# Piecewise exponentials and a 65-column value matmul in the causal attention of an eight-core kernel

**Profile.** How to read it: one execution, slowest core, us unless ns; L and a number is a source line. 1 busy time by engine, 2 the same in 40 slices (tenths; PEclk the granted TensorE clock), 3 DMA queues, 4 the chain that set the end, 5 groups by cost and what they waited for, 6 DMA issues and landing times.

```text
span 7375.2 us, 34710 instructions; the slowest of 8 cores (7338.1 to 7375.2 us)
## 1 busy us (share of the span) xinstructions
PE 2849.7 (39%) x8998; PEld 867.1 (12%) x8998; DVE 1975.2 (27%) x4263; ACT 1210.2 (16%) x1846; POOL 315.6 (4%) x358
## 2 busy tenths in 40 slices
PE   0034224224224221054445555344446555555521
PEld 0011001001001000021112111011112111111100
DVE  8852661661661661211100000212210000000021
ACT  0010110110110110011001111133323222222200
POOL 0000000000000000010101111000000000000000
PEclk9995556556556555577778777555567555555566
DMA  2212004004004004366666555200021000000024
GB/s 51 47 29 25 4 0 59 4 0 59 4 0 59 4 0 84 62 73 68 73 69 70 61 61 61 25 1 1 1 33 13 3 3 5 3 3 3 3 45 128
DMA packets 612560, 239.32 MB, mean 32 GB/s; under 512 B 511314, under 2 KB 598994, under 8 KB 612338
## 3 DMA queue, kind: packets, MB, share of 16 engines
q0 software_dynamic: 393760, 116.50, 15.7%
q1 hardware_dynamic: 218610, 120.60, 7.8%
HBM read 284.17 MB, written 25.17 MB: 42 GB/s over the span
## 4 chain that ended last, share of the span: by engine, by line
DMA 28%; PE 24%; DVE 24%; ACT 13%; issue 8%; DVEq 2%; SPq 0%; ACTq 0%; POOLq 0%
DMA wstq<-l_wqkvT 8%; ACT ptcol L2014 4%; PE PS L2033 3%; PE PS L2039 3%; PE PS L2010 3%; PE PS L762 3%; DMA maskb<-masksf 3%; DMA wst<-l_wd 3%; DVE csre L910 2%; DVE csim L913 2%; DMA wgu<-l_wu 2%; DMA wgu<-l_wg 2%; ACT ptw L1828 2%; DMA wfc<-l_wout 2%; PE PS L1948 2%
## 5 line engine op out<-in xcount | busy, mean ns | idle before, releaser
L1636 PE MATMUL PS<-xnb_q,wstq 128*128 128x512 bf16 x1024 | 360.7, 517 | 323.4 <-DMA wstq<-l_wqkvT 300.9
L2014 ACT ACTIVATE ptcol<-PS,negmb 128x2048 bf16<-128x2048 f32 (+15 forms) x256 | 298.9, 1167 | 971.8 <-PE PS L2010 971.8
L932 PE MATMUL PS<-sqt,psum 128*32 128x512 bf16 x128 | 76.5, 597 | 949.0 <-DVE sqt L926 949.0
L2033 PE MATMUL PS<-ptcol,A_tm 128*64 128x512 bf16 (+3 forms) x640 | 258.0, 521 | 475.6 <-DVE ptcol L2018 475.6
L1512 PE MATMUL PS<-xnb,wgu 128*128 128x512 bf16 x1024 | 286.0, 450 | 349.7 <-DMA xnb<-xn 235.0
L2018 DVE TENSOR_TENSOR ptcol<-ptcol,cmask 128x128 bf16<-128x128 bf16 x256 | 57.6, 225 | 1246.3 <-ACT ptcol L2014 1246.3
L2010 PE MATMUL PS<-xn_fm,g 64*128 64x512 bf16 (+3 forms) x640 | 258.0, 520 | 126.5 <-DMA A_fm<-outsb 126.0
L2039 PE MATMUL PS<-ptcol,ones1b 128*1 128x512 bf16 (+3 forms) x640 | 269.7, 543 | 0.0
L762 PE MATMUL PS<-xn_fm,wfc 128*128 128x512 bf16 x512 | 220.9, 609 | 99.2 <-DMA wfc<-l_win 47.0
L543 PE MATMUL PS<-xq_fm,wqT 128*128 128x512 bf16 x256 | 58.0, 391 | 494.2 <-DMA wqT<-wq_st 494.2
L885 ACT ACTIVATE sinb<-frac 128x512 bf16<-128x512 f32 x128 | 73.5, 621 | 987.8 <-DVE frac L878 987.8
(11 more groups left out here) (267 smaller groups left out, 4389.7 us busy)
## 6 DMA issues: line engine op xcount, KB each, us to landing
wstq<-l_wqkvT POOLq DMA_DIRECT2D x128, 256.0 KB, 4.6
wfc<-l_win POOLq DMA_DIRECT2D x64, 256.0 KB, 4.3
wgu<-l_wg POOLq DMA_DIRECT2D x32, 512.0 KB, 6.3
wgu<-l_wu POOLq DMA_DIRECT2D x32, 512.0 KB, 6.1
wst<-l_wd POOLq DMA_DIRECT2D x32, 512.0 KB, 7.2
xt<-x SPq DMA_DIRECT2D x16, 512.0 KB
wfc<-l_wout POOLq DMA_DIRECT2D x32, 256.0 KB, 4.5
xt_l<-x SPq DMA_DIRECT2D x16, 512.0 KB
```

Source lines behind the costliest of these rows:

```text
L1636: e.matmul(_b, _s, _m, start=(_d == 0), stop=(_d == 7)),
L2014: a_p = op("scalar", lambda e, _n=nq * 128, _h=h: e.activation(ptcol[:, 0:_n], PS[:, 0:_n], AF.Exp, bias=negmb2[:, _h:_h + 1], scale=0.125 ...
L2033: e.matmul(PS[0:64, OB0 + _q * 128:OB0 + _q * 128 + _w], _a, _p, start=_st, stop=_sp))
```

**Timings so far.**

| | value |
|---|---|
| time, median of 3 runs | 7363.59 us (7357.92 to 7373.38) |
| the profiled execution's own time | 7376.87 us |
| its span (slowest core, core 1) | 7375.2 us |
| spans of the 8 cores | 7338.1 to 7375.2 us |
| mean granted TensorE clock, core 1 | 0.638 |
| busy: TensorE / VectorE / ScalarE | 2849.7 / 1975.2 / 1210.2 us |
| window of the 16 heads | about 5674 to 7028 us |

**Computes.**

```python
    A_hidden = A.transpose(0, 2, 1, 3).reshape(b, s, H)
    qa = (A_hidden @ Wqa.T + bqa).reshape(b, s, NH, HD).transpose(0, 2, 1, 3)
    ka = (A_hidden @ Wka.T + bka).reshape(b, s, NH, HD).transpose(0, 2, 1, 3)
    g = jnp.einsum('bhqd,bhkd->bhqk', qa, ka) * SCALE
    causal = pos[:, None] >= pos[None, :]
    g = jnp.where(causal[None, None], g, -jnp.inf)
    pg = jax.nn.softmax(g, axis=-1)
    out = jnp.einsum('bhqk,bhkd->bhqd', pg, A)
```

**Modification.** The exponential of a key tile is cut into pieces of up to 512 columns, each waiting only for its own score matmul. The score matmuls of the next key tile wait only for the exponential that last read their bank, and not through the ScalarE queue for everything before. The value columns of a key tile are copied by VectorE into a tile `a65` (two buffers) whose 65th column is ones, so that a single set of matmuls, with 65 weight columns, gives outputs and denominators; the separate matmuls with `ones1b` are gone. Each value matmul waits for the piece of the exponential that holds its last column, and the first also for the mask and the copy.

```diff
--- before.py
+++ after.py
@@ -1994,54 +1994,67 @@
 
     OB0 = 2048
     out_tm = A_fm
+    a65 = [kb.S(f"a65_{i}", (128, 65), BF16) for i in range(2)]
+    op("vector", lambda e: e.memset(a65[0][:, 64:65], 1.0))
+    op("vector", lambda e: e.memset(a65[1][:, 64:65], 1.0))
+    ap_prev = [0, 0, 0, 0]
     for h in range(16):
         pair, half = h // 2, h % 2
-        lastmm = None
+        pv_last = None
         for kt in range(16):
             nq = 16 - kt
+            npc = (nq * 128 + 511) // 512
+            b65 = kt % 2
+            if pv_last is not None:
+                wait("vector", "te", pv_last)
+            asl = A_tm[:, pair * T + kt * 128 + half * 64:
+                       pair * T + kt * 128 + half * 64 + 64]
+            v_a = op("vector", lambda e, _b=b65, _a=asl: e.tensor_copy(
+                a65[_b][:, 0:64], _a), "dve")
             kasl = bass.AP(ka, half * 64 * (8 * T) + pair * T + kt * 128,
                            [[8 * T, 64], [1, 128]])
-            mmS = None
-            for sub in range((nq * 128 + 511) // 512):
-                w = min(512, nq * 128 - sub * 512)
+            mmS_v = []
+            for subp in range(npc):
+                w = min(512, nq * 128 - subp * 512)
                 qasl = bass.AP(qa, half * 64 * (8 * T) + pair * T
-                               + kt * 128 + sub * 512, [[8 * T, 64], [1, w]])
-                mmS = op("tensor", lambda e, _o=sub * 512, _k=kasl, _q=qasl,
-                         _w=w, _r=half * 64: e.matmul(
-                             PS[:, _o:_o + _w], _k, _q, start=True, stop=True,
-                             tile_position=(_r, 0)), "te")
-            wait("scalar", "te", mmS)
-            a_p = op("scalar", lambda e, _n=nq * 128, _h=h: e.activation(
-                ptcol[:, 0:_n], PS[:, 0:_n], AF.Exp,
-                bias=negmb2[:, _h:_h + 1], scale=0.125), "act")
-            wait("vector", "act", a_p)
+                               + kt * 128 + subp * 512, [[8 * T, 64], [1, w]])
+                if ap_prev[subp]:
+                    wait("tensor", "act", ap_prev[subp])
+                mv = op("tensor", lambda e, _o=subp * 512, _k=kasl, _q=qasl,
+                        _w=w, _r=half * 64: e.matmul(
+                            PS[:, _o:_o + _w], _k, _q, start=True, stop=True,
+                            tile_position=(_r, 0)), "te")
+                mmS_v.append(mv)
+            if pv_last is not None:
+                wait("scalar", "te", pv_last)
+            ap_now = []
+            for subp in range(npc):
+                w = min(512, nq * 128 - subp * 512)
+                wait("scalar", "te", mmS_v[subp])
+                a_p = op("scalar", lambda e, _o=subp * 512, _w=w, _h=h:
+                         e.activation(ptcol[:, _o:_o + _w], PS[:, _o:_o + _w],
+                                      AF.Exp, bias=negmb2[:, _h:_h + 1],
+                                      scale=0.125), "act")
+                ap_now.append(a_p)
+                ap_prev[subp] = a_p
+            wait("vector", "act", ap_now[0])
             v_m = op("vector", lambda e: e.tensor_tensor(
                 ptcol[:, 0:128], ptcol[:, 0:128], cmask[:], ALU.mult), "dve")
             wait("tensor", "dve", v_m)
-            wait("tensor", "act", a_p)
-            asl = A_tm[:, pair * T + kt * 128 + half * 64:
-                       pair * T + kt * 128 + half * 64 + 64]
-            chunks = []
+            wait("tensor", "dve", v_a)
             for b in range(kt // 4, 4):
                 qt0 = max(kt, 4 * b)
                 wdt = (4 * b + 3 - qt0 + 1) * 128
-                chunks.append((qt0, wdt, kt == 0, kt == 4 * b + 3))
-            for qt0, wdt, st_flag, sp_flag in chunks:
-                op("tensor", lambda e, _q=qt0, _w=wdt, _a=asl,
-                   _p=ptcol[:, (qt0 - kt) * 128:(qt0 - kt) * 128 + wdt],
-                   _st=st_flag, _sp=sp_flag:
-                   e.matmul(PS[0:64, OB0 + _q * 128:OB0 + _q * 128 + _w],
-                            _a, _p, start=_st, stop=_sp))
-            for ci, (qt0, wdt, st_flag, sp_flag) in enumerate(chunks):
-                lastmm = op("tensor", lambda e, _q=qt0, _w=wdt,
-                            _p=ptcol[:, (qt0 - kt) * 128:(qt0 - kt) * 128 + wdt],
-                            _st=st_flag, _sp=sp_flag:
-                            e.matmul(PS[64:65, OB0 + _q * 128:OB0 + _q * 128 + _w],
-                                     ones1b[:], _p, start=_st, stop=_sp,
-                                     tile_position=(0, 64)),
-                            "te" if ci == len(chunks) - 1 else None)
-            wait("scalar", "te", lastmm)
-            wait("vector", "te", lastmm)
+                st_flag, sp_flag = kt == 0, kt == 4 * b + 3
+                hi_piece = ((qt0 - kt) * 128 + wdt - 1) // 512
+                wait("tensor", "act", ap_now[hi_piece])
+                pv_last = op("tensor", lambda e, _q=qt0, _w=wdt, _b=b65,
+                             _p=ptcol[:, (qt0 - kt) * 128:
+                                      (qt0 - kt) * 128 + wdt],
+                             _st=st_flag, _sp=sp_flag:
+                             e.matmul(PS[0:65, OB0 + _q * 128:OB0 + _q * 128 + _w],
+                                      a65[_b][:, 0:65], _p,
+                                      start=_st, stop=_sp), "te")
         wait("vector", "te", kb.cnt("te"))
         if h > 0:
             wait("vector", "st", kb.cnt("st"))
```

**Predicted.** The prediction took the chain of exponential pieces to bound each head's tiles: 76 us become 48, and 28 us times 16 heads is 450; with 28 more for overlap and clock, 478 us off gives 6886 us, range 6800 to 6955.

**After the run.** Run time went down by 6.2%.

The changed kernel takes 6912.2 us (median of 8 runs, 6898.22 to 6932.78) against 7366.8 us before: ratio 0.9379, 95% interval 0.9359 to 0.9399, 455 us less. The profiled execution has a span of 6901.2 us (core 6).

A forecast was written before the change was run, and what follows sets the result against it.

The forecast's parts named there:

- The base sum: Tiles of a head: exponentials 26 us, first scores 10, hand-overs 4, last value matmuls 6, masks 2; 76 become 48, 450 saved.
- The 7.75 us: Widest key tile before the change: its stages run strictly one after another, 7.75 us, expected to become 4.1.
- The 28 us added for overlap and clock: In the heads: overlapping exponentials or another TensorE clock could each give 20 to 60 us more; 28 was taken.
- the chain of pieces: In the widest tile: four exponentials of 0.69 us, 2.8 with gaps, stay on the path of 4.1 us.
- the mask hides behind the second piece: In each key tile: only tiles of one piece still show the mask, 2 us a head.
- The prediction's path: Widest tile: first scores 0.65 us, four exponentials 2.8, hand-over 0.24, one value matmul 0.43, together 4.1 us.
- The hand-over from mask to value matmul: Before TensorE's value matmul: 0.24 us, taken from the old kernel and used for the hand-over to the last value matmul.
- The strongest way to a slower kernel: Heads: no overlap, added exponentials 100 us, hand-overs 92, ScalarE's 400 us half again as slow; about 7510 us, slower 0.02.

**Why the prediction was right, and where its reasons were not.**

The main cause: a key tile no longer passes through five stages one after another. Cutting the exponential into pieces lets TensorE's later score matmuls and ScalarE's later pieces run beside the path, and the 65-column matmul takes a whole set of matmuls off it. The widest tile fell from 8.13 to 3.86 us, a head from 85.4 to 57.1, and the 16 heads account for 452 of the 455 us measured. With the exponential in pieces but the ones matmuls kept, the kernel took 0.948 of the time before; with the 65-column matmul but the exponential whole, 0.974; with both, 0.938.

**The base sum was right in size, in part by luck.** It put a head's tiles at 48 us and the saving at 450 us. From the first score matmul of a head to the last value matmul's end the trace has 48.7 us (5703.88 to 5752.59), and the saving was 452 us. But the sum went along another path than the kernel does, and its errors cancelled, as shown below. (The 7.75 us that it gave for the widest tile before were counted from the tile's second score matmul; from the first it is 8.13. The sum for a head did not use them.)

**The 28 us added for overlap and clock were wrong.** The prediction took these off on the grounds that consecutive exponentials may overlap and that a denser TensorE may be granted a higher clock. Exponentials do overlap: four take 2.42 us and not 2.74. But that lies off the path. The clock went the other way, from 0.56 to 0.50 in the heads. Without these 28 us the sum reads 6914 us, and 6912.2 was measured.

**The path was named wrongly.** The prediction said that the chain of pieces sets a tile's period, that the last value matmul waits for the last piece, and that the mask hides behind the second piece. With the later pieces cut to half their columns the ratio was 0.9375 against the changed kernel's 0.9379, so the pieces are hidden. With the mask left out it was 0.9296: 61 us, and 4.8 us a head in the traces. The path is: first score matmul to ScalarE 0.67 to 0.71 us, first piece 0.69, mask with hand-overs 0.68, then all value matmuls at 0.427 for 512 columns, and 0.11 more at the change to the next scores. The prediction's path was first scores 0.65, every piece at 0.69, a hand-over of 0.24 and one value matmul of 0.43. For four pieces the tile took 3.86 us, and by the prediction's terms 4.1; for three 3.47 and 3.4; for two 3.04 (5732.12 to 5735.16) and 2.7; for one piece 2.62 (5743.94 to 5746.56) and, with the mask's 0.58 in place of the hand-over, 2.35. Too much for the tiles of four pieces and too little for those of one and two: that these cancel over a head is luck. In the tiles of four pieces the pieces come close behind the mask's path: without the mask such a tile took 3.70 instead of 3.79 us. The pace agrees with the Trainium skill, "TensorE: Matmul & The Clock Gate", section "Part 1: The HAM clock gate", which gives 426.7 ns at the lower level.

**The hand-over from mask to value matmul was mis-sized**, 0.24 us taken over from the kernel before and 0.35 to 0.37 measured. The changed kernel has a third wait there, for the value copy. Without that wait, and the one for the first piece that the mask implies, the gap was 0.14 us, the ratio 0.9331 and a head 2.6 us shorter. Nearly all of that came from the tiles of one to three pieces; those of four were then held by the pieces.

**The ones matmuls were worth less than their length.** At the lower clock they take 16 us a head, 256 us in all. Taking them out with the exponential left whole gave 191 us of some 7345, and on top of the pieces only 1.05%, 77 us. The difference goes with the clock: with the ones matmuls in the kernel of pieces it was 0.75 in the heads, and without them 0.50. The tiles in which it was up show what it gives back: four ones matmuls in 0.97 us instead of 1.76. Busy time alone is not what the clock follows. With TensorE filled up to 583 busy us of 730 by matmuls of 64 partitions it stayed at 0.50; with fillers of 128 partitions it was 0.54 to 0.59. The Trainium skill says on the same page and section that activity releases the throttle; the first of these two runs doesn't bear that out for TensorE's busy time, the second and the kernel with ones matmuls do in part. Why the ones matmuls lifted it so far more stays open.

**The strongest way to a slower kernel**, ScalarE slowed by half while reading PSUM that TensorE writes, did not show: an exponential of 512 columns takes 685 ns after and 687 before.

**What to carry to other kernels.**

When a chain is cut into pieces, write down for each engine's queue what its first piece must pass through: here it was the one short mask, with its hand-overs, that every later matmul stood behind, and not the long exponential. Do it for each width of tile, since the longest path changes with it. Take out of the queue at such a point every wait that another one implies. And don't price removed TensorE work at its length alone: read the granted clock of the stretch, since it can fall when matmuls are removed (here from 0.75 to 0.50 without the ones matmuls).

**What the runs showed of the hardware.**

- A wait that is already met isn't free behind a blocking one. From the mask's end to the value matmul it was 0.14 us with one wait on TensorE's queue, 0.24 to 0.25 with two (the kernel before, and the pieces with ones matmuls) and 0.35 to 0.37 with three (the changed kernel, and the 65-column matmul with the exponential whole).
- Consecutive exponentials of 512 columns run at a pace of 0.58 us though one takes 0.685.
- The granted clock was 0.50 with TensorE busy 583 of 730 us, and 0.75 with it busy 528 of 890. The first had 64 times 512 columns a head of matmuls over 64 partitions and 34 over 128, the second 34 and 68. With 34 and 64 it was 0.54 to 0.59, so these counts don't settle it either.
